# Router work of the last token group moved two shared passes forward

**Trace summary.** How to read it: one execution, slowest core, us unless ns; L and a number is a source line. 1 busy time by engine, 2 the same in 40 slices (tenths; PEclk the granted TensorE clock), 3 DMA queues, 4 the chain that set the end, 5 groups by cost and what they waited for, 6 DMA issues and landing times.

```text
span 1424.1 us, 24235 instructions
## 1 busy us (share of the span) xinstructions
PE 1345.5 (94%) x8816; PEld 944.2 (66%) x8816; DVE 838.0 (59%) x1672; ACT 598.4 (42%) x1303; POOL 391.6 (27%) x364
## 2 busy tenths in 40 slices
PE   6999999999999998878778999999999999999997
PEld 3456565666666564564677977777777777777786
DVE  3556566665657565788756246556566565665662
ACT  2256666565657563542312134333343332433331
POOL 0120201011010270006865523332323234223231
PEclk9999999999999999999889999999999999999999
DMA  8672515151422396326214189899899998998952
GB/s 332 155 209 69 121 30 119 38 119 39 109 79 68 78 175 207 137 64 224 90 46 144 36 270 336 257 338 349 247 346 287 312 341 257 348 351 251 343 119 33
DMA packets 85910, 266.07 MB, mean 187 GB/s; under 512 B 14688, under 2 KB 15072, under 8 KB 76256
## 3 DMA queue, kind: packets, MB, share of 16 engines
q1 hardware_dynamic: 38352, 172.98, 36.8%
q0 software_dynamic: 24016, 47.55, 15.9%
q10 hardware_dynamic: 23424, 43.98, 9.2%
HBM read 191.97 MB, written 41.58 MB: 164 GB/s over the span
## 4 chain that ended last, share of the span: by engine, by line
PE 60%; DMA 21%; DVE 8%; issue 7%; ACT 2%; POOL 1%; POOLq 0%; DVEq 0%; SPq 0%; ACTq 0%
DMA out<-arena,slot_tok 18%; PE psum L883 12%; PE psum L1067 8%; PE psum L910 8%; PE psum L1107 6%; PE psum L898 6%; PE psum L923 5%; PE psum L1072 5%; PE psum L973 2%; DMA out<-arena 2%; PE psum L1056 1%; DVE arena2b L1383 1%; PE psum L900 1%; PE psum L987 1%; PE psum L830 1%
## 5 line engine op out<-in xcount | busy, mean ns | idle before, releaser
L1067 PE MATMUL psum<-wbuf,arena 128*128 128x352 f32 x1024 | 324.0, 459 | 0.0
L1383 DVE TENSOR_REDUCE arena2b<-psum 128x1 f32<-128x128 f32 (+7 forms) x256 | 191.9, 753 | 135.9 <-PE psum L900 133.9
L1067 PEld LDWEIGHTS psum<-wbuf,arena 128*128 128x128 f32 x1024 | 189.1, 190 | 87.3
L1168 ACT ACTIVATE arena2b<-psum,arena2b 128x128 f32<-128x128 f32 (+7 forms) x256 | 190.0, 743 | 130.0 <-DVE arena2b L1383 124.4
L1678 DVE TENSOR_TENSOR guT_lo<-psum,guT_hi 128x256 fp32r<-128x256 f32 x192 | 59.2, 350 | 276.1 <-ACT guT_hi L1287 275.8
L1295 ACT ACTIVATE arena<-psum 128x352 f32<-128x352 f32 x96 | 44.6, 465 | 405.2 <-PE psum L1067 260.3
L815 POOL DMA_INDIRECT out<-arena,slot_tok x64 | 105.7, 1651 | 334.0 <-DMA out<-arena,slot_tok 261.5
L910 PE MATMUL psum<-ident,arena2b 128*128 128x128 f32 x1152 | 173.9, 277 | 9.2 <-DVE arena2b L328 5.9
L883 PE MATMUL psum<-hT,wg 128*128 128x512 f32 x384 | 181.8, 601 | 0.4
L898 PE MATMUL psum<-ks,qs 128*128 128x512 f32 (+3 forms) x384 | 150.7, 451 | 6.5 <-ACT arena2b L1168 5.1
L328 ACT COPY arena2b<-psum 128x512 f32<-128x512 f32 (+2 forms) x192 | 101.8, 530 | 91.2 <-PE psum L910 90.6
(11 more groups left out here) (161 smaller groups left out, 2143.5 us busy)
## 6 DMA issues: line engine op xcount, KB each, us to landing
wbuf<-wgu SPq DMA_DIRECT2D x64, 1408.0 KB, 8.9
wbuf<-wd ACTq DMA_DIRECT2D x61, 512.0 KB, 5.6
qs<-arena2a SPq DMA_DIRECT2D x124, 128.0 KB, 2.3
ks<-arena2a SPq DMA_DIRECT2D x124, 128.0 KB, 2.4
wbuf<-wd ACTq DMA_DIRECT2D x61, 192.0 KB, 10.6
wm<-wmod SPq DMA_DIRECT2D x6, 1024.0 KB, 13.9
xs<-x SPq DMA_DIRECT2D x4, 1024.0 KB, 12.8
out<-boga POOLq DMA_DIRECT2D x32, 128.0 KB, 11.5
```

The source lines that it names most:

```text
L1067: last = nc.tensor.matmul(psum[:, 2 + up, 0:F], xeT[m % 2][:, k, :], gu_of(wbuf[e % WB])[:, k, cols], start=(k == 0), stop=(k == KD - 1))
L1168: nc.scalar.activation(prob[:, n % 4, 0:w], s_bank(n)[:, 0:w], ACT.Exp, bias=low[:, i % 2, h:h + 1], scale=-1.0, accum_out=den[:, i % 2, h ...
L1383: nc.vector.tensor_reduce(low[:, i % 2, h:h + 1], s_bank(n)[:, 0:(i + 1) * P], AX_X, ALU.min)\
```

**Timings so far.**

| what | value |
|---|---|
| time, median of 3 | 1428.06 us (1422.22 to 1430.72) |
| the profiled execution | 1425.81 us, span 1424.1 us |
| PE busy | 1345.5 us, 94% |
| DVE busy | 838.0 us, 59% |
| ACT busy | 598.4 us, 42% |
| POOL busy | 391.6 us, 27% |
| chain that ended last, by engine | PE 60%, DMA 21%, DVE 8%, issue 7% |
| its largest line | DMA out<-arena,slot_tok 18% |

**Task.**

```python
h = _layernorm(x) * (1 + cb) + sb
logits = h @ gate_w.T                       # 2048 x 64 experts
topk_w, topk_idx = top_k(softmax(logits), 6)
# pos: a token's place in its expert, by order of tokens; kept if pos < 128
buf[expert, pos] = h                        # 64 x 128 rows
d = (silu(buf @ w_gate) * (buf @ w_up)) @ w_down
y = sum_k topk_w * d[expert, pos]
y += (silu(h @ sh_gate.T) * (h @ sh_up.T)) @ sh_down.T     # the shared expert
x = x + gb * y
```

**Modification.** Group 3's normalization moves from pass 3 to pass 1 (two tiles before the product, two behind it), its turned rows and logits from pass 4 to pass 2, its choice from passes 5 and 6 to 3 and 4, its counts from 6 to 4 and its places from 7 to 5. GpSimd issues the scatters of group 3 before the third shared add in place of the fourth, and VectorE takes the slots at pass 14 in place of 15.

```diff
--- before.py
+++ after.py
@@ -448,10 +448,10 @@
         AFTER = [("pos", 0, 0), ("lg", 1, 0), *four("op", 2), ("op", 3, 0), ("op", 3, 1), ("pos", 1, 0), ("op", 3, 2),
                  ("op", 3, 3)]
         AFTER_BANKS = (5, 4, 7, 0, 1, 2, 3, 5, 6, 7, 0)
-        WITH_PASS = {0: [*four("th", 2), ("lg", 2, 0)], 2: [("pos", 2, 0)], 4: [*four("th", 3), ("lg", 3, 0)],
-                     6: [("pos", 3, 0)]}
+        WITH_PASS = {0: [*four("th", 2), ("lg", 2, 0)], 2: [("pos", 2, 0), *four("th", 3), ("lg", 3, 0)],
+                     4: [("pos", 3, 0)]}
         WITH_BANKS = (5, 7, 4)
-        SCATTER_AT = {0: 1, 1: 2, 3: 3}
+        SCATTER_AT = {0: 1, 1: 2, 2: 3}
         ROUTED_AT = 5
         bank_of, one_before, in_bank = {}, {}, {}
         in_order = [BESIDE[u] for u in sorted(BESIDE)] + AFTER + [key for n in sorted(WITH_PASS) for key in WITH_PASS[n]]
@@ -1215,10 +1215,10 @@
                     elif n == 1:
                         deviation(3)
                         exp_logits(2)
-                    elif n == 4:
+                    elif n == 2:
                         for k in range(KD):
                             keep_h(3, k)
-                    elif n == 5:
+                    elif n == 3:
                         exp_logits(3)
 
                 def step(g, b, last):
@@ -1574,14 +1574,13 @@
                         rest_of_shared(1)
                     elif n == 1:
                         pick(2, [1, 2])
+                        for t in range(2, GT):
+                            normalize(3, t)
                     elif n == 2:
                         count(2)
                     elif n == 3:
-                        for t in range(0, 4):
-                            normalize(3, t)
-                    elif n == 5:
                         pick(3, [1, 2])
-                    elif n == 6:
+                    elif n == 4:
                         count(3)
 
                 def in_pass(n):
@@ -1591,15 +1590,16 @@
                             normalize(2, t)
                     elif n == 1:
                         pick(2, [0])
+                        for t in range(0, 2):
+                            normalize(3, t)
                     elif n == 2:
                         pick(2, [3, 4])
                     elif n == 3:
                         place(2)
+                        pick(3, [0])
+                    elif n == 4:
+                        pick(3, [3, 4])
                     elif n == 5:
-                        pick(3, [0])
-                    elif n == 6:
-                        pick(3, [3, 4])
-                    elif n == 7:
                         place(3)
 
                 def step(g, b, last):
@@ -1721,7 +1721,7 @@
                 rest_of_rows(0)
                 for n, (m, q) in enumerate(passes):
                     kind, e = item(m)
-                    if n == 2 * FIRST - 1:
+                    if n == 2 * FIRST - 2:
                         take_slots()
                     rest_of_hidden(n - 1)
                     weigh(n - 2)
```

**Predicted.** VectorE was taken to pace the shared passes, the scatter-add chain and TensorE the end. Shared passes some 1 us sooner and a 1.2 us gather wait gone summed to about -2 us of 1428: 1426 us, range 1418 to 1434.

**Effect.** Change in run time: +0.40%.

The changed kernel takes 1430.03 us (median of 20 runs, 1425.38 to 1439.03), the kernel before 1424.51 us in 20 runs (1421.02 to 1430.72). The ratio is 1.0040, with a 95% interval of 1.0028 to 1.0052: 5.5 us slower by the medians. That is small, but the interval lies wholly above 1.

What follows compares the result with a forecast made beforehand.

Steps and rivals of the forecast that it cites:

- the sum of the shared passes: Shared passes: group 2's counts hold a bank but overlap VectorE's idle 12.91 us; the passes end some 1 us sooner.
- The product behind group 3's places: VectorE's product following group 3's places: at about 758 in pass 5, where it came at 769.85 in pass 7.
- The terms ahead of it: Passes 1 and 2, after group 3's normalizations enter pass 1: product 3.5 us later in pass 1, 5 us in pass 2.
- A second term: End of the shared passes: two bare passes without router work must still be run, priced at 11.0 us.
- The wait of TensorE for the first routed gather: Start of the routed stage: slots taken a pass sooner, gather leaves before 813.71, TensorE's 1.2 us wait goes.
- GpSimd's scatters of group 3: GpSimd gains nothing: group 2's places come 12 us later, its 32 us of scatters end near 771; group 3's began at 770.51.
- The slower way that was named: Pass 1 normalization waits for group 2's row store, later scatters delay slots: 4 and 3 us more, 1434; slower 0.14.

**Why the prediction was wrong.**

The prediction was 1426 us, 2 us faster. The kernel became 5.5 us slower (1430.03 against 1424.51 us, ratio 1.0040, interval 1.0028 to 1.0052). The time lies in the range, the direction is wrong. That the time is only 4 us off, while the difference is 7.5 us off, is in part luck: the forecast started from 1428.06 us, the median of three runs, and 20 runs of the same kernel have 1424.51.

**The main cause.** Group 3's rows are turned right behind group 2's count matmuls, and the third of four turned blocks goes to the PSUM bank that holds those counts. TensorE waits 2.12 us for VectorE to read them. The granted clock then falls from 2.4 to 1.2 GHz, and the logits take 7.06 us for 3.76, the next half of the shared expert 3.5 us for 2.0. With the third and fourth block in the two other banks of the rotation, and nothing else altered, the wait was 0.29 us, the logits took 3.76 us, VectorE's products of passes 2 and 3 were 18.3 us apart for 25.8, and the kernel took 0.9997 (0.9984 to 1.0009) of the time before. With the banks left as they are and the wait filled by four matmuls whose result is never read, the logits also took 3.76 us and the products were 20.1 us apart. So of that interval the wait itself is worth 1.8 us (20.1 against 18.3) and the clock 5.6 us. Of the whole time the filling recovered about half (ratio 1.0018, 1.0004 to 1.0031, which just meets the interval of the changed kernel), as the clock then fell behind later waits; the banks recovered all of it. Why the clock falls behind one wait and not behind another is left open: in the changed kernel it fell behind one of 2.12 us and stayed full behind one of 2.62 us.

**The step that failed** is the sum of the shared passes, where it says that the counts of group 2 hold a bank for the turned rows but overlap VectorE's idle time, and so puts this at nothing. The product behind group 3's places was to start at 758, in pass 5. Counted from pass 0 it started 5.8 us later than that (75.0 us behind pass 0, where 758 meant 69.2). The terms ahead of it were near: pass 1's product was forecast 3.5 us later and came 2.9 us later, pass 2's was forecast 5 and came 4.5. Behind them VectorE idles 14.23 us until TensorE has done the next half, so what delays TensorE there is not hidden: the wait for the bank, and the slow clock behind it, for which the sum had no term. With the two banks changed the same product came 67.9 us behind pass 0, 1.4 us earlier than forecast. The kernel before had a low clock on this work as well (0.50 from 734 to 736 us), but there the four blocks followed each other without a wait, and the clock was full again ahead of the logits.

**A second term was mis-sized.** The change adds one pair of passes without router work, priced at 11.0 us by the pair right behind the router work of before. In the changed kernel the first such pair took 11.2 us but the next 12.95 us, as every later pair up to pass 13 does in both kernels. Only the first pair is short, and each kernel has one, so the pair that was added is one of 12.95 us: another 1.9 us against the forecast. Why the first is short no run shows; perhaps TensorE is ahead by then.

**What was right.** The wait of TensorE for the first routed gather, 1.2 us, went: passes 14 and 15 came 1.4 us closer. With the order of the scatters and the taking of the slots put back, and the router work left in front, the wait was 1.2 us again and the ratio 1.0048 (1.0032 to 1.0064). Also right was that GpSimd's scatters of group 3 would start no sooner, since those of group 2 start later. They were later than forecast, group 2's by 17.4 us instead of 12 (54.8 us behind pass 0's product, for 37.4 before), but the slots still came in time for pass 14. The routed stage was unchanged, 604 us from the product of pass 15 to the end in both.

**The slower way that was named did not happen.** VectorE did not wait for the store of group 2's rows in pass 1 (its normalization followed the logits' subtraction within 0.1 us), nor for the slots at pass 14. The kernel went slower by a way that was not named as one.

The sum from rows then closes: +7.07 us up to pass 9, -1.43 us at the first gather, nothing between or behind, together +5.6 us. The medians differ by 5.5 us; single executions of the changed kernel spread over 14 us, so an agreement this close is partly luck. With the banks changed it is +1.4 and -1.4 us, and no difference measured: what remains of moving the work is small, and without gain. In the passes behind the repaired interval the clock fell once more there, and products 3 to 9 were 46.0 us apart for 44.2 in the changed kernel.

The Trainium skill, page "TensorE: Matmul & The Clock Gate", section "Part 1: The HAM clock gate", says that half clock is TensorE's default and that activity releases it. Its subsection "A second HAM failure mode: psum-queue depth-cycling" tells of a bf16 kernel that cycles through PSUM banks, in which small idle times between groups of matmuls were enough to make the clock swing. By that a wait can cost more than its length. The trace agrees at this wait, 2.12 us of waiting and 5.6 us of slower work behind it, and not at the one of 2.62 us, behind which the clock stayed full.

**What to carry to other kernels.**

Rotating a small set of PSUM banks is part of a schedule: if the order of pieces is changed, look at which piece each bank held last, and who still has to read it. Where another engine idles for TensorE, a new wait of TensorE is not hidden, and the work behind it may run at half clock: a forecast should carry both prices, here 3.76 and 7.06 us for the logits, even if it can't say which will hold. And if a change touches one stage, time the stage from its own first instruction: here two profiled executions had equal spans and hid a loss of 5.6 us, as one had reached the stage 5.0 us sooner.

**What the runs showed of the hardware.**

Behind a wait of 2.12 us the granted clock fell to 0.50, and it stayed low while TensorE ran its logits for 7.06 us without a pause, and into the half behind them (715 to 730 us: 0.59, 0.50, 0.54). The fall did not always come at once: behind the same wait, eight transposes took 1.97 us in one run and 1.09 us in another, and in both the logits took 7.06 us. Not every wait of this length was followed by a fall: behind one of 2.62 us in the same execution the clock was 1.00. Keeping the engine busy in one place did not rid the passes of low stretches: with all waits of the third pass (pass 2) filled, the clock was 1.00 from 740 to 745 us and 0.76 from 745 to 750 us, where the changed kernel had 0.68 and 1.00.

A matmul of the identity with 256 columns of float32 took 0.44 us at full clock (12 in 5.34 us) and shows as two records in the trace (24 for 12); to plan filler from the mean time of one record gives twice the filling. The float32 transposes show one record each (16 for 16).
